# The q product of a fused attention block in plain float32, with its moving weights in pieces of 128 columns

## The chip, the core and the metric

The kernel runs on one core of a Trainium2 chip. The metric is the device time of one execution in microseconds (us), and lower is better. Engines are named as the profile names them: PE is TensorE (PEld its weight loads), DVE is VectorE, ACT is ScalarE, POOL is GpSimd, SP is SyncE, whose queue issues most DMAs.

## The reference

The program is one layer of a transformer over x of 4 x 2048 tokens with 512 features, all in float32. Attention is over the 16 heads of one token, not over the sequence:

```
x = x + attn(layernorm(x));  x = x + ffn(layernorm(x))
q = x @ Wq + bq                         # 512 -> 512, 16 heads of 32
kv = (x @ Wdown + bdown) @ Wup + bup    # 512 -> 128 -> 1024, split in k and v per head
q, k = rope(q), rope(k)
att = softmax(einsum('bthd,btgd->bthg', q, k) / sqrt(32))   # heads against heads
out = einsum('bthg,btgd->bthd', att, v) @ Wout + bout
ffn: 512 -> 64, each of the 64 through 16 relu units of its own, back to 512
```

Both heads' vectors of a product belong to the same token and are turned by the same angle, so the rotation drops out of the products and the kernel leaves it out.

## The kernel before

The 8192 tokens are 32 blocks of 256 (two tiles of 128 tokens). Four blocks are in flight: in step s, block s gets its latent, q, k and v; block s-1 its scores, softmax and head outputs; block s-2 its output product; block s-3 the feed-forward part; and block s+1 is normalised and transposed. The order of work on each engine is written out by hand in its step function, and semaphores tie the engines together. Steps 0 to 5 are unrolled, steps 6 to 29 are a hardware loop of two steps per turn, and the last steps and a tail are unrolled again.

PE's order in a step is: scores of s-1 (L1159), latent of s (L1173), transposes of the second layer norm's rows of s-3 (L1135, from out_tok), q product of the first tile (L1190), feed-forward input (L1201), q product of the second tile, k and v (L1233), output product (L1253), hidden sums (L1219), transposes of the normalised x of s+1 (L1135, from xn), head outputs (L1266), feed-forward output (L1280).

Large products run in float32r, a rounded form of float32. To keep precision, each operand is split into a rounded part and a remainder, and three passes are added up: high by high, high by low, low by high (PASSES). For the transposed x, ACT writes the rounded part from PSUM (copy_hi, L595 to L599, two instructions of 128x512, one per PSUM bank), and DVE subtracts it from PSUM for the remainder (split_lo, L823 to L829). The latent and the q product read both parts. The weights are split once at the start, ACT's rounded part in weights_high (L650), DVE's remainder in weights_low (L838); Wq is loaded into h_ffn's space for that. The q product (L1182 to L1192) of one tile is 12 matmuls: for each of three passes and four chunks of 128 features, 128x128 of the transposed x stand in the array and 512 columns of Wq move. Scores, head outputs, hidden sums and the transposes are in plain float32: the scores use 64x32 of the array at a time, the head outputs 32x32, the hidden sums 128x64 (one product per tile, in the two halves of the columns), each in its own place of the array.

ACT's order at the end of a step is: the rounded part of the hidden sums (g_high, L717), copy_hi of block s+1 (L770), the first layer norm's square sums (L643), the evacuation of the head outputs (L613), and in the next step the second layer norm's rows out_tok (L628), for which PE's transposes of out_tok wait. DVE's order there is: remainder of the hidden sums, remainder of the transposed x of s+1, output sum (L937), and then the next scores' maximum (L872).

Of the kernel before, what the change touches and what calls it, by code (L numbers as in the profile page):

```python
# [34 lines left out]
F32R = mybir.dt.float32r  # L35
# [26 lines left out]
def preln_block(nc, x, Wq, bq, Wdown, bdown, Wup, bup, Wout, bout,  # L62
# [11 lines left out]
    with ExitStack() as ctx:  # L74
        def sb(name, shape, dt=F32):
            return ctx.enter_context(nc.sbuf_tensor(name, shape, dt))

        def sem(name):
            return ctx.enter_context(nc.semaphore(name))


        wq = [sb(f"wq_{n}", [P, KC, D], F32R) for n in ("hi", "lo")]
        wd = [sb(f"wd_{n}", [P, KC, LAT], F32R) for n in ("hi", "lo")]
        wk = [sb(f"wk_{n}", [P, H, DH], F32R) for n in ("hi", "lo")]
        wv = [sb(f"wv_{n}", [P, H, DH], F32R) for n in ("hi", "lo")]
# [31 lines left out]
        rstd1 = sb("rstd1", [P, TILES])  # L117
        xn = sb("xn", [P, TILES, D])
        xT = [sb(f"xT_{n}", [P, KC, TOK], F32R) for n in ("hi", "lo")]
        lat = [sb(f"lat_{n}", [P, TOK], F32R) for n in ("hi", "lo")]  # L120
        lat_v = [sb(f"lat_v_{n}", [P, TILES, C, QUAD, R], F32R) for n in ("hi", "lo")]
        q_col = sb("q_col", [P, TILES, 32, H])
# [23 lines left out]
        out_tok = [sb(f"out_tok{i}", [P, TILES, D]) for i in range(2)]  # L146


        wq_raw = h_ffn[:, :, :].rearrange("p i t -> p (i t)").rearrange("p (c n) -> p c n", c=KC)
        wo_raw = [half[:, :, :, :, :].rearrange("p q c t d -> p (q c t d)").rearrange("p (c n) -> p c n", c=2)  # L150
                  for half in (o_quad, o_heads)]
        wu_raw = x1b[0][:, :, :].rearrange("p t d -> p (t d)").rearrange("p (h two d) -> p h two d", two=2, d=DH)
# [47 lines left out]
        xn_ready = sem("xn_ready")  # L200
        xT_done = sem("xT_done")
        xT_hi = sem("xT_hi")
        xT_split = sem("xT_split")
        lat_done = sem("lat_done")
        lat_hi = sem("lat_hi")
# [123 lines left out]
        def _(sp):  # L329
# [36 lines left out]
            def weight_in(i, raw, src):  # L366
                sp.dma_start(raw, src).then_inc(weights_in[i], 16)
# [2 lines left out]
            weight_in(1, wu_raw, Wup.rearrange("p (h two d) -> p h two d", two=2, d=DH))  # L370
            with nc.allow_non_contiguous_dma(reason="128 words, once"):
                sp.dma_start(bd_col[:, :], bdown.rearrange("(p a) -> p a", a=1)).then_inc(bd_in, 16)
            weight_in(2, wq_raw, Wq.rearrange("(c p) n -> p c n", p=P))
            sp.dma_start(x_tok[1][:, :, :], x_blocks[1]).then_inc(x_in[1], 16)
            b_kv = bup.rearrange("(a h two d) -> two a h d", a=1, two=2, d=DH)
            for row, src in zip(bias_rows, (bq.rearrange("(a h d) -> a h d", a=1, d=DH), b_kv[0], b_kv[1])):
# [51 lines left out]
        def weight_parts(part):  # L428

            return [(wd[part][:, :, :], wd_raw[:, :, :]), (wk[part][:, :, :], wu_raw[:, :, 0, :]),  # L430
                    (wv[part][:, :, :], wu_raw[:, :, 1, :]), (wq[part][:, :, :], wq_raw[:, :, :]),
                    (wo[part][:, 0:2, :], wo_raw[0]), (wo[part][:, 2:4, :], wo_raw[1]),
                    (wi[part][:, :, :, :], wi_raw[:, :, :].unsqueeze(2).to_broadcast([P, KC, 2, M])),
                    (w2o[part][:, :], w2_raw[:, :])]

        WEIGHT_OF = (0, 1, 1, 2, 3, 3, 4, 5)
        W_D, W_K, W_V, W_Q, W_O, W_I, W_2 = 1, 2, 3, 4, 6, 7, 8

        @block.gpsimd
        def _(pool):  # L440
# [153 lines left out]
        def _(act):  # L594
            def copy_hi(b, done, hi, ready, bank):  # L595

                for i in range(2):
                    wait_half(act, done, b, i)
                    nc.scalar.copy(hi[:, 2 * i:2 * i + 2].rearrange("p c t -> p (c t)"),  # L599
                                   ps[:, bank + i, :]).then_inc(ready, 1)  # L600

            def wait_half(eng, signal, b, i):

                eng.wait_ge(signal, b * 2 + (i + 1))

            def outputs_evacuated(b):

                if isinstance(b, int) and b == 0:
                    act.wait_ge(weights_lo, W_O)
                wait_block(act, o_moved, 16, b - 1)  # L610
                for t in range(TILES):
                    wait_half(act, o_done, b, t)
                    nc.scalar.copy(o_quad[:, :, :, t, :].rearrange("p q c j -> p c q j"),  # L613
                                   ps[:, BANK_O + t, :].rearrange("p (j c q) -> p c q j", c=KC, q=QUAD)
                                   ).then_inc(o_evacuated, 1)
# [34 lines left out]
            def weights_high(first, last):  # L650
                for n, (hi, raw) in list(enumerate(weight_parts(HI)))[first:last]:
                    act.wait_ge(weights_in[WEIGHT_OF[n]], 32 if WEIGHT_OF[n] in (3, 5) else 16)
                    nc.scalar.copy(hi, raw).then_inc(weights_hi, 1)
# [66 lines left out]
            def first_step():  # L720
                act.wait_ge(bd_in, 16)
                ln1_sums(1, 1)
                latent_hi(0)
                latent_v_hi(0)
                latent_v_lo(0)
                ln1_square_sums(1, 1)
                ln1_apply(1, 1)
                copy_hi(1, xT_done, xT[HI], xT_hi, BANK_XT)
                act.wait_ge(diag_zeroed, 2)
                wait_block(act, k_ready, 1, 0)  # L730
                keys_to_diagonal(act, range(QUAD // 2, QUAD))
                ln1_sums(2, 0)
                ln1_square_sums(2, 0)
                latent_hi(1)

            def step(s, par):
                if live(s - 3):
                    ln2_apply(s - 3, 1 - par)
                    copy_hi(s - 3, x2T_done, x2T[HI], x2T_hi, BANK_OT)
                if live(s - 1):  # L740
                    exps(s - 1, 0)
                if live(s) and not at(s, 1):
                    latent_hi(s)
                if live(s - 1):
                    exps(s - 1, 1)
                if live(s):
                    latent_v_hi(s)
                    latent_v_lo(s)
                if at(s, 1):
                    weights_high(W_Q, W_2)  # L750
                if at(s, 3):
                    act.wait_ge(tables_in, 16 * TABLE_DMAS)
                if live(s - 3):
                    ffn_input_biased(s - 3)
                    relus(s - 3, 0)
                if live(s - 2):
                    outputs_hi(s - 2)
                if live(s - 3):
                    relus(s - 3, 1)
                if live(s + 1):  # L760
                    ln1_apply(s + 1, 1 - par)
                if at(s, 1):
                    wait_block(act, p_turned, TILES, 0)
                    probs_to_diagonal(act, range(C // 2, C))
                if live(s + 2):
                    ln1_sums(s + 2, par)
                if live(s - 3):
                    g_high(s - 3)
                if live(s + 1):
                    copy_hi(s + 1, xT_done, xT[HI], xT_hi, BANK_XT)  # L770
                if live(s + 2):
                    ln1_square_sums(s + 2, par)
                if live(s - 1):
                    outputs_evacuated(s - 1)
# [35 lines left out]

            weights_high(0, W_V)
            ln1_of_first_block()
            copy_hi(0, xT_done, xT[HI], xT_hi, BANK_XT)
            weights_high(W_V, W_Q)
            run_steps(act, first_step, step, TAIL)
            tail(BLOCKS - 3, BLOCKS - 2, BLOCKS - 1)

# [1 line left out]
        def _(dve):  # L819
# [144 lines left out]
            def step_one():  # L964

                center_scores(0)
                sum_exps(0)
                invert_sums(0)
                turn(1, k_done, k_col, BANK_XT, k_turned)
                turn_probs(0)  # L970
                turn_v_rows(0)
                turn_v(1)
                turn(1, q_done, q_col, BANK_S, q_turned)
                split_lo(2, xT_hi, xT[HI], xT[LO], xT_split, BANK_XT)
                weights_low(W_Q, W_O)

            def step(s, par):
                if at(s, 1):
# [135 lines left out]
            ln1_apply_of_first_block()  # L1114
            weights_low(W_D, W_V)
            split_lo(0, xT_hi, xT[HI], xT[LO], xT_split, BANK_XT)
            weights_low(W_V, W_Q)
            run_steps(dve, first_step, step, TAIL)
            tail(BLOCKS - 3, BLOCKS - 2, BLOCKS - 1)

# [1 line left out]
        def _(pe):  # L1122
            def wait_half(signal, b, i):
                pe.wait_ge(signal, b * 2 + (i + 1))
# [42 lines left out]
            def latent(b):  # L1167

                weights(b, W_D)
                wait_block(pe, xT_split, 2, b)  # L1170
                for n, (a, w) in enumerate(PASSES):
                    for c in range(KC):
                        last = nc.tensor.matmul(ps[:, BANK_XT, 0:TOK], wd[w][:, c, :], xT[a][:, c, :],  # L1173
                                                start=(n + c == 0), stop=(n == 2 and c == KC - 1))
                last.then_inc(lat_done, 1)
# [5 lines left out]

            def q_product(b, t):  # L1182

                weights(b, W_Q)
                if live(b - 1):
                    wait_half(s_centered, b - 1, t)
                tok = slice(P * t, P * t + P)
                for n, (a, w) in enumerate(PASSES):
                    for c in range(KC):
                        last = nc.tensor.matmul(ps[:, BANK_S + t, :], xT[a][:, c, tok], wq[w][:, c, :],  # L1190
                                                start=(n + c == 0), stop=(n == 2 and c == KC - 1))
                last.then_inc(q_done, 1)  # L1192

            def ffn_input(b, *bank_users):
# [202 lines left out]
```

## Time and profile before

| | us |
|---|---|
| two runs: median (lowest to highest) | 851.72 (851.09 to 852.35) |
| the profiled execution: its time | 848.84 |
| the profiled execution: span of the profile | 847.0 |
| PE busy | 809.3 |
| DVE busy | 684.2 |
| POOL busy | 617.7 |
| ACT busy | 545.2 |

The profile comes from one execution. The span runs from its first instruction to its last. A busy time is the time in which an engine worked on anything; matmuls are pipelined, and their ends in the trace are modelled. A chain is followed back from the last instruction to what released each step of it.

### The profile page before, as it was taken

What the parts mean: (1) busy time and instruction counts of PE and PEld (TensorE: products, weight loads), DVE (VectorE), ACT (ScalarE), POOL (GpSimd) and SP (SyncE); (2) the same over time, 40 slices, a digit from 0 to 9 for tenths busy, and PEclk for the clock granted to TensorE, in tenths of its full rate; (3) what the DMA queues carried; (4) which work ended last, traced back from release to release, by engine and by line L of the source; (5) the groups of instructions that cost most, each with busy time, mean ns of one, the idle gap of its engine ahead of it and who ended that gap; (6) DMA issues with size and microseconds to landing.
All of it is one profiled execution on the core that took longest, in us unless ns stands there. A gap on an engine that the chain in (4) does not pass through costs nothing.

```text
span 847.0 us, 26414 instructions
## 1 busy us (share of the span) xinstructions
PE 809.3 (96%) x10504; PEld 682.8 (81%) x10504; DVE 684.2 (81%) x1026; ACT 545.2 (64%) x1142; POOL 617.7 (73%) x587
## 2 busy tenths in 40 slices
PE   3889999999999999999999999999999999999795
PEld 3667888888888888888888888888888888888674
DVE  5788888888788888788888878888878888887856
ACT  5556666677666667667666766666776666675343
POOL 4688787777778777778777777877777887776831
PEclk9999999999999999999999999999999999999999
DMA  8444443444443454453345444335444334534401
GB/s 239 136 139 135 129 132 114 149 157 139 152 130 118 111 161 140 151 154 110 113 138 160 135 152 134 113 110 161 143 148 155 114 116 129 161 112 130 136 14 75
DMA packets 58597, 113.16 MB, mean 134 GB/s; under 512 B 15936, under 2 KB 32320, under 8 KB 58560
## 3 DMA queue, kind: packets, MB, share of 16 engines
q1 hardware_dynamic: 58064, 111.86, 43.4%
q10 hardware_dynamic: 496, 0.79, 0.4%
q8 instruction: 26, 0.43, 0.2%
q14 instruction: 11, 0.09, 0.0%
HBM read 54.41 MB, written 33.03 MB: 103 GB/s over the span
## 4 chain that ended last, share of the span: by engine, by line
PE 89%; DVE 5%; POOL 2%; ACT 1%; DMA 1%; issue 1%; SPq 0%; ACTq 0%; DVEq 0%; POOLq 0%
PE ps L1253 20%; PE ps L1190 20%; PE ps L1233 10%; PE ps L1219 7%; PE ps L1266 7%; PE ps L1135 7%; PE ps L1201 5%; PE ps L1173 5%; PE ps L1159 5%; PE ps L1280 4%; DMA x_tok<-in_L_attn_x_dram 1%; DVE k_col L835 0%; DVE v_col L835 0%; DVE h_ffn L1043 0%; POOL v_col L466 0%
## 5 line engine op out<-in xcount | busy, mean ns | idle before, releaser
L674 ACT ACTIVATE h_ffn<-s_ffn,b_col,w_col 128x256 f32<-128x256 f32 x244 | 126.7, 590 | 4.8 <-issue 2.1
L511 POOL TENSOR_TENSOR prob<-prob,p_rsum 128x512 f32<-128x512 f32 x64 | 66.6, 1061 | 84.8 <-DVE p_rsum L892 84.8
L717 ACT ACTIVATE g_parts<-ps,b_col 64x128 fp32r<-64x128 f32 x62 | 22.5, 362 | 140.4 <-PE ps L1219 139.7
L520 POOL TENSOR_TENSOR oT_lo<-o_heads,oT_hi 128x512 fp32r<-128x512 f32 x60 | 76.6, 1300 | 42.2 <-ACT oT_hi L622 42.2
L835 DVE STREAM_TRANSPOSE k_col<-ps 128x512 f32<-128x512 f32 x64 | 64.0, 1078 | 24.3 <-PE ps L1233 24.3
L466 POOL TENSOR_TENSOR q_col<-q_col,bq_col 128x1024 f32<-128x1024 f32 x32 | 77.2, 2413 | 5.4 <-DVE q_col L835 5.4
L466 POOL TENSOR_TENSOR k_col<-k_col,bk_col 128x1024 f32<-128x1024 f32 x32 | 77.5, 2421 | 0.6 <-DVE k_col L835 0.6
L466 POOL TENSOR_TENSOR v_col<-v_col,bv_col 128x1024 f32<-128x1024 f32 x32 | 77.1, 2409 | 0.4 <-DVE v_col L835 0.4
L529 POOL TENSOR_TENSOR x_res<-x_res,bo_row 128x1024 f32<-128x1024 f32 x32 | 76.9, 2402 | 0.0
L537 POOL TENSOR_TENSOR x1b<-x,bo_row 128x1024 f32<-128x1024 f32 x31 | 74.0, 2388 | 0.0
L1190 PE MATMUL ps<-wq_hi,xT_hi 128*128 128x512 f32 x256 | 72.0, 403 | 0.1
L1253 PE MATMUL ps<-wo_hi,oT_hi 128*128 128x512 f32 x256 | 69.3, 393 | 2.3 <-issue 1.6
L1253 PE MATMUL ps<-wo_hi,oT_lo 128*128 128x512 f32 x256 | 69.2, 392 | 0.0
L1190 PE MATMUL ps<-wq_hi,xT_lo 128*128 128x512 f32 x256 | 69.2, 392 | 0.0
L1253 PE MATMUL ps<-wo_lo,oT_hi 128*128 128x512 f32 x256 | 68.9, 391 | 0.0
L1190 PE MATMUL ps<-wq_lo,xT_hi 128*128 128x512 f32 x256 | 68.9, 391 | 0.0
L835 DVE STREAM_TRANSPOSE q_col<-ps 128x512 f32<-128x512 f32 x64 | 67.0, 1049 | 2.2 <-PE ps L1190 2.2
L599 ACT CAST x2T_hi<-ps 128x512 fp32r<-128x512 f32 x64 | 34.4, 590 | 51.9 <-PE ps L1135 51.9
L1219 PEld LDWEIGHTS ps<-h_ffn,w_diag 128*64 128x64 f32 x992 | 53.6, 137 | 13.6 <-issue 10.7
L835 DVE STREAM_TRANSPOSE v_col<-ps 128x512 f32<-128x512 f32 x64 | 63.3, 1063 | 1.1
L1219 PE MATMUL ps<-h_ffn,w_diag 128*64 128x128 f32 x992 | 61.5, 277 | 2.5 <-DVE h_ffn L1047 2.5
L1266 PE MATMUL ps<-p_diag,v_rows 128*32 128x128 f32 x2048 | 62.5, 274 | 0.5 <-DMA p_diag<-pT 0.5
(155 smaller groups left out, 2131.8 us busy)
## 6 DMA issues: line engine op xcount, KB each, us to landing
x_tok<-in_L_attn_x_dram SPq DMA_DIRECT2D x32, 512.0 KB, 4.3
x_res<-in_L_attn_x_dram SPq DMA_DIRECT2D x32, 512.0 KB, 5.0
k_diag<-k_col SPq DMA_DIRECT2D x126, 128.0 KB, 2.4
o_dram<-o_quad SPq DMA_DIRECT2D x31, 512.0 KB, 2.7
o_heads<-o_dram SPq DMA_DIRECT2D x124, 128.0 KB, 3.0
out_dram<-out_tok SPq DMA_DIRECT2D x31, 512.0 KB, 3.4
p_diag<-pT SPq DMA_DIRECT2D x248, 32.0 KB, 1.9
h_ffn<-in_L_attn_Wq_dram SPq DMA_DIRECT2D x1, 1024.0 KB, 9.3
```

What stands on the lines that cost most here:

```text
L466: nc.gpsimd.tensor_tensor(v, v, bias_col[:, :].unsqueeze(1).to_broadcast([P, TILES * 32, H]), ALU.add).then_inc(ready, 1)
L511: nc.gpsimd.tensor_tensor(prob[:, t], prob[:, t], p_rsum[:, t, :].unsqueeze(2).to_broadcast([P, QUAD * R, H]), ALU.mult).then_inc(p_ready, 1)
L520: nc.gpsimd.tensor_tensor(of_tile(oT[LO], t), o_heads[:, :, :, t, :], of_tile(oT[HI], t).bitcast(F32), ALU.subtract).then_inc(oT_split, 1)
L529: nc.gpsimd.tensor_tensor(x_res[par][:, :, :], x_res[par][:, :, :], bo_row[:, :].unsqueeze(1).to_broadcast([P, TILES, D]), ALU.add).then_i ...
L537: nc.gpsimd.tensor_tensor(x1b[par][:, :, :], x1_sb[:, :, :], bo2_row[:, :].unsqueeze(1).to_broadcast([P, TILES, D]), ALU.add).then_inc(x1b ...
L674: last = nc.scalar.activation(h_sb[:, n, :], s_sb[:, :], ACT.Relu, bias=b1_col[:, n:n + 1], scale=w1_col[:, n:n + 1])
L835: nc.vector.transpose(col[:, t].rearrange("p j h -> p h j"), ps[:, bank + t, :].rearrange("p (h d) -> p h d", d=DH)).then_inc(turned, 1)
L1190: last = nc.tensor.matmul(ps[:, BANK_S + t, :], xT[a][:, c, tok], wq[w][:, c, :], start=(n + c == 0), stop=(n == 2 and c == KC - 1))
L1219: last = nc.tensor.matmul(ps[M * t:M * t + M, bank + t, 0:P], w2_diag[:, n, :], h_sb[:, n, P * t:P * t + P], start=(n == 0), stop=(n == HA ...
L1233: last = nc.tensor.matmul(ps[:, bank + t, :], lat[a][:, P * t:P * t + P], weight[w][:, :, :].rearrange("p h d -> p (h d)"), start=(n == 0) ...
L1253: last = nc.tensor.matmul(ps[:, BANK_S + t, :], oT[a][:, c, t].rearrange("p q j -> p (q j)"), wo[w][:, c, :], start=(n + c == 0), stop=(n ...
L1266: last = nc.tensor.matmul(ps[rows, BANK_O + t, :].rearrange("p (c r o h) -> p c r o h", c=C, o=2, h=H)[:, :, pair], v_rows[:, t, quad, pai ...
```

## The change

The q product no longer uses the split operands. ACT writes the transposed x to a new buffer xT_full in plain float32, and makes the rounded part from that buffer instead of from PSUM, with a wait for its own copy between. PE multiplies xT_full by Wq, which now has its own space and is neither rounded nor split; it waits for the weight's DMA and for the full copy. The moving side is cut in four pieces of 128 columns, each with its own accumulation over the four chunks: 16 products for a tile in place of 12, 32 for a block in place of 24. The latent keeps its three passes, and also waits for the full copy. The order numbers of the other weights move up by one.

```diff
-        wq = [sb(f"wq_{n}", [P, KC, D], F32R) for n in ("hi", "lo")]
+        wq = sb("wq", [P, KC, D])
+        xT_full = sb("xT_full", [P, KC, TOK])
...
-            weight_in(2, wq_raw, Wq.rearrange("(c p) n -> p c n", p=P))
+            weight_in(2, wq[:, :, :], Wq.rearrange("(c p) n -> p c n", p=P))
...
+            def copy_xT(b):
+
+                for i in range(2):
+                    full = xT_full[:, 2 * i:2 * i + 2].rearrange("p c t -> p (c t)")
+                    wait_half(act, xT_done, b, i)
+                    nc.scalar.copy(full, ps[:, BANK_XT + i, :]).then_inc(xT_copied, 1)
+                    wait_half(act, xT_copied, b, i)
+                    nc.scalar.copy(xT[HI][:, 2 * i:2 * i + 2].rearrange("p c t -> p (c t)"), full).then_inc(xT_hi, 1)
...
-                    copy_hi(s + 1, xT_done, xT[HI], xT_hi, BANK_XT)
+                    copy_xT(s + 1)
...
-            copy_hi(0, xT_done, xT[HI], xT_hi, BANK_XT)
-            weights_high(W_V, W_Q)
+            copy_xT(0)
...
-            weights_low(W_V, W_Q)
...
                 wait_block(pe, xT_split, 2, b)
+                wait_block(pe, xT_copied, 2, b)
...
             def q_product(b, t):
 
-                weights(b, W_Q)
+                if isinstance(b, int) and b == 0:
+                    pe.wait_ge(weights_in[2], 16)
+                wait_block(pe, xT_copied, 2, b)
                 if live(b - 1):
                     wait_half(s_centered, b - 1, t)
-                tok = slice(P * t, P * t + P)
-                for n, (a, w) in enumerate(PASSES):
+                for n in range(D // P):
+                    cols = slice(P * n, P * n + P)
                     for c in range(KC):
-                        last = nc.tensor.matmul(ps[:, BANK_S + t, :], xT[a][:, c, tok], wq[w][:, c, :],
-                                                start=(n + c == 0), stop=(n == 2 and c == KC - 1))
+                        last = nc.tensor.matmul(ps[:, BANK_S + t, cols], xT_full[:, c, P * t:P * t + P], wq[:, c, cols],
+                                                start=(c == 0), stop=(c == KC - 1))
                 last.then_inc(q_done, 1)
```

## Rows read from the trace of the kernel before

**Rows 1.** Page: busy time by engine, granted clock in 40 slices, chain by engine.

```profile
PE 809.3 (96%) x10504; PEld 682.8 (81%) x10504; DVE 684.2 (81%) x1026; ACT 545.2 (64%) x1142; POOL 617.7 (73%) x587
...
PEclk9999999999999999999999999999999999999999
...
PE 89%; DVE 5%; POOL 2%; ACT 1%; DMA 1%; issue 1%; SPq 0%; ACTq 0%; DVEq 0%; POOLq 0%
```

**Rows 2.** Chain of waits, 422 to 448 us: start, length, what.

```profile
424.84 2.77 PE ps L1190 x12
427.61 1.43 PE ps L1201 x12
429.04 2.75 PE ps L1190 x12
```

**Rows 3.** Groups by line and shape: count, busy us, mean ns, idle before.

```profile
L1266 PE MATMUL ps<-p_diag,v_rows 128*32 128x128 f32 x2048 | 62.5, 274 | 0.5 <-DMA p_diag<-pT 0.5
L1219 PE MATMUL ps<-h_ffn,w_diag 128*64 128x128 f32 x992 | 61.5, 277 | 2.5 <-DVE h_ffn L1047 2.5
...
L1219 PEld LDWEIGHTS ps<-h_ffn,w_diag 128*64 128x64 f32 x992 | 53.6, 137 | 13.6 <-issue 10.7 <-DVE h_ffn L1047 2.8
...
L599 ACT CAST xT_hi<-ps 128x512 fp32r<-128x512 f32 x64 | 34.6, 591 | 9.4 <-PE ps L1135 8.7
...
L1173 PE MATMUL ps<-xT_hi,wd_lo 128*128 128x256 f32 x128 | 20.3, 280 | 0.1
...
L1173 PEld LDWEIGHTS ps<-xT_hi,wd_lo 128*128 128x128 f32 x128 | 17.4, 192 | 0.2 <-issue 0.2
```

**Rows 4.** PE timeline in two narrow windows, at 440.00 and 442.95 us.

```profile
439.96 0.33 PE L1219 MATMUL ps<-h_ffn,w_diag 128*64 128x128 f32 x2
...
442.88 0.32 PE L1266 MATMUL ps<-p_diag,v_rows 128*32 128x128 f32 x4
```

**Rows 5.** PE timeline, 420 to 450 us: start, first start to last end.

```profile
423.81 1.03 PE L1135 MATMUL ps<-ident,out_tok 128*128 128x128 f32 x8
...
439.96 1.97 PE L1219 MATMUL ps<-h_ffn,w_diag 128*64 128x128 f32 x32
...
442.88 1.95 PE L1266 MATMUL ps<-p_diag,v_rows 128*32 128x128 f32 x64
...
448.33 0.62 PE L1173 MATMUL ps<-xT_lo,wd_hi 128*128 128x256 f32 x4
448.79 1.04 PE L1135 MATMUL ps<-ident,out_tok 128*128 128x128 f32 x8
```

**Rows 6.** ACT timeline, 442 to 448 us.

```profile
442.80 1.08 ACT L599 CAST xT_hi<-ps 128x512 fp32r<-128x512 f32 x2
443.90 0.72 ACT L643 ACTIVATE x_unread<-x_tok,neg_mean 128x512 uint8<-128x512 f32 x1
...
446.27 1.53 ACT L628 ACTIVATE out_tok<-x,shift,rstd 128x512 f32<-128x512 f32 x2
```

**Rows 7.** DVE timeline, 443 to 448 us.

```profile
443.47 1.29 DVE L827 TENSOR_TENSOR xT_lo<-ps,xT_hi 128x512 fp32r<-128x512 f32 x2
445.61 1.29 DVE L937 TENSOR_TENSOR out_tok<-ps,x1b 128x512 f32<-128x512 f32 x2 [0.85 <-PE ps L1280]
447.40 0.69 DVE L872 TENSOR_REDUCE s_max<-ps 128x32 f32<-128x512 f32 x1 [0.50 <-PE ps L1159]
```

**Rows 8.** Chain of waits in step 3, where PE waits for out_tok.

```profile
72.32 1.53 ACT out_tok L628 x2
...
73.90 1.09 PE ps L1135 x8
```

**Rows 9.** Timeline of the first 28 us.

```profile
13.06 1.90 ACT L653 CAST wq_hi<-h_ffn 128x2048 fp32r<-128x2048 f32 x1
...
14.04 1.20 PE L1173 MATMUL ps<-xT_hi,wd_hi 128*128 128x256 f32 x4 [1.49 <-DVE xT_lo L827]
...
27.62 0.74 PE L1173 MATMUL ps<-xT_hi,wd_hi 128*128 128x256 f32 x4 [0.17 <-DVE xT_lo L827]
```

More of the change, by code:

```diff
@@ L146, in preln_block @@
         out_tok = [sb(f"out_tok{i}", [P, TILES, D]) for i in range(2)]
-        wq_raw = h_ffn[:, :, :].rearrange("p i t -> p (i t)").rearrange("p (c n) -> p c n", c=KC)
         wo_raw = [half[:, :, :, :, :].rearrange("p q c t d -> p (q c t d)").rearrange("p (c n) -> p c n", c=2)
@@ L202, in preln_block @@
         xT_hi = sem("xT_hi")
+        xT_copied = sem("xT_copied")
         xT_split = sem("xT_split")
@@ L430, in weight_parts @@
             return [(wd[part][:, :, :], wd_raw[:, :, :]), (wk[part][:, :, :], wu_raw[:, :, 0, :]),
-                    (wv[part][:, :, :], wu_raw[:, :, 1, :]), (wq[part][:, :, :], wq_raw[:, :, :]),
+                    (wv[part][:, :, :], wu_raw[:, :, 1, :]),
                     (wo[part][:, 0:2, :], wo_raw[0]), (wo[part][:, 2:4, :], wo_raw[1]),
@@ L434, in weight_parts @@
                     (w2o[part][:, :], w2_raw[:, :])]
-        WEIGHT_OF = (0, 1, 1, 2, 3, 3, 4, 5)
-        W_D, W_K, W_V, W_Q, W_O, W_I, W_2 = 1, 2, 3, 4, 6, 7, 8
+        WEIGHT_OF = (0, 1, 1, 3, 3, 4, 5)
+        W_D, W_K, W_V, W_O, W_I, W_2 = 1, 2, 3, 5, 6, 7
         @block.gpsimd
@@ L727, in first_step @@
                 ln1_apply(1, 1)
-                copy_hi(1, xT_done, xT[HI], xT_hi, BANK_XT)
+                copy_xT(1)
                 act.wait_ge(diag_zeroed, 2)
@@ L749, in step @@
                 if at(s, 1):
-                    weights_high(W_Q, W_2)
+                    weights_high(W_V, W_2)
                 if at(s, 3):
@@ L974, in step_one @@
                 split_lo(2, xT_hi, xT[HI], xT[LO], xT_split, BANK_XT)
-                weights_low(W_Q, W_O)
+                weights_low(W_V, W_O)
             def step(s, par):
```

## The prediction

> **What bounds the kernel now.** I read the page first, then the chain of waits in the middle of the run, then the groups of instructions by line and shape, and last the timelines of single engines. The page shows PE busy for 96% of the span, with 89% of the chain that ended last on it, at a granted clock of nine tenths or more of 2.4 GHz in every slice [rows 1]. In the window of the chain the q product of one block is two stretches of 12 matmuls, 2.77 and 2.75 us, together 5.52 us, with nothing of another engine between them [rows 2]. One step lasts 24.98 us (the transposes of the second layer norm begin at 423.81 and again at 448.79 [rows 5]), so what PE needs more or less for a block in steady state comes straight into the time, 32 times. Before the change one matmul of 512 columns takes 5.52 / 24 = 230 ns.
>
> **Part 1, the products themselves.** The change removes 24 matmuls per block and adds 32 of 128 moving columns in plain float32. The question is what one of those costs. The trace holds float32 products already, none of them with 128 stationary columns. All of them are recorded twice: the hidden sums issue 16 per block and have 992 records for 31 blocks, the head outputs 32 per block and 2048 records for 32 blocks [rows 3]. So a product is two passes, and 32 products are 64 passes of 128 columns.
>
> A careless reading of the hidden sums takes 1.97 us for 16 products, 123 ns for each, and would make 32 products cost 3.9 us, a gain. It is wrong, because two of these products run side by side: each fills only 64 columns of the array, and at 439.96 two records lie within 0.33 us although one lasts 0.28 by itself. Of the head outputs, which fill 32x32 corners, four lie within 0.32 us [rows 3, 4]. Sixteen pairs in 1.97 us are (1.97 - 0.28) / 15 = 113 ns for a pass; sixteen fours in 1.95 us are 112 ns [rows 5]. The q product fills the array with each product (128x128 stationary), so nothing can run beside it and a pass costs the whole of this. A second sign says the same: a pass of 128 columns in float32 is drawn with 274 to 277 ns, like a float32r matmul of 256 columns with 280 [rows 3]. It streams at half the rate.
>
> Two rows bound the pass. The transposes (128x128 stationary, 128 float32 columns, one pass) run at (1.03 - 0.27) / 7 = 109 ns. The float32r matmuls of the latent (128 stationary columns, a load of 192 ns hidden behind each, 256 columns, thus as long a stream) run at (0.62 - 0.28) / 3 = 113 ns [rows 3, 5]. The one has the right stream, the other the right weight load; I take 111. 64 x 0.111 = 7.10 us against 5.52: **+1.58 us per block, +50.6 us** for 32 blocks (ends: 109 gives +1.46 and 46.6 us, 113 gives +1.71 and 54.8 us).
>
> The new loop loads stationary columns for every 128 moving ones where the old one had 512 to hide them. That loads hide behind streams of this length is seen at the latent. The Trainium skill says otherwise (TensorE: Matmul & The Clock Gate, "The mechanism"): a weight load overlaps a running matmul only where the row groups differ, which full-height products never do. The trace disagrees at the latent, where 192 ns of load and 107 of stream repeat every 113 ns; its price stands as a rival below.
>
> **Part 2, the copies on ACT.** copy_xT puts four dependent copies where two independent ones stood: a full copy from PSUM, a wait for it, the rounded copy from that. Two take 1.08 us now, one of them 0.59, so the second starts 0.49 after the first [rows 3, 6]. A wait on an instruction just ended costs about 0.05 (out_tok ends at 72.32 + 1.53 = 73.85, PE goes on at 73.90 [rows 8]). Four take 0.59 + 0.05 + 0.49 + 0.59 + 0.05 + 0.59 = 2.36 us, 1.28 more. ACT has 64% load, but not here: from 442.80 to the end of out_tok at 447.80 it has no gap [rows 6], so everything behind the copies comes 1.28 later: the square sums, the evacuation of the head outputs and out_tok, the normalised rows for which the transposes on PE wait. These start at 448.79 now, 0.99 after out_tok's end at 447.80. Then out_tok ends at 449.08, the transposes begin at 449.13: **a new wait of 0.34 us on PE** in each step of this pattern. The hardware loop covers steps 6 to 29, and I count steps 4 and 5 in: 26 x 0.34 = 8.8 us. Ends: nothing, if the copies overlap more than I think; 0.55 us a step (14.3 us) if PE's restart and a slower pair cost 0.2 more.
>
> Beside that the copies stay hidden. The rounded second half comes at 442.80 + 2.36 = 445.16, its remainder on DVE takes 0.65 and ends at about 445.9 where it now ends at 444.76; the sum behind it (1.29) moves from 445.61 to 445.9 and ends at 447.2, before the next scores' maximum at 447.40 [rows 7]. The latent that reads the remainder begins after 447.3, so 1.4 us are left. The evacuated head outputs leave for DRAM 1.28 later and are read a step later. PE's two new waits for the full copy ask for something that is done before the remainder, for which it waits anyway. SP and POOL get no new instruction, and the weight's DMA keeps its place in SP's queue. All else that hangs on the q product (its turn on DVE, the bias on POOL, the keys' DMA) moves together with PE's later work, and waits that were covered by PE's time are covered better.
>
> **Part 3, start.** The rounding of the weights (1.90 us on ACT at 13.06, and its twin on DVE) goes. But the first latent waits on xT_lo at 14.04, and the second at 27.62 again [rows 9]; there the four copies are on the path, up to 1.28 each. Against this, in the first steps DVE and POOL set the pace (they hold 7% of the chain [rows 1]) and part of a longer product lies beside them. Net between -1 and +2.6; I take +1.
>
> **Sum.** 50.6 + 8.8 + 1 = +60.4. On the profiled execution (848.84 us, span 847.0) that is 909.2; on the median of the runs, 851.72, it is 912.1. I forecast **912 us**, 7.1% slower.
>
> **Rivals.** (a) *The copies stay hidden*: if ACT finishes its four copies within the 0.95 us that are to spare, part 2 is nothing: 851.7 + 50.6 + 1 = 903. For it: the margin is decided by 0.3 us of my own adding up. Against: no gap on ACT anywhere behind the copies. 26%.
>
> (b) *Faster: a pass streams one column per cycle*, as the float32r matmuls do. Then a pass costs a quarter of one of these, 57.5 ns, 64 of them 3.68 us, 1.84 less than now: 851.7 - 58.9 + 8.8 + 1 = 803, PE still the busiest (DVE has 684 us, POOL 618). It decides if a pass takes less than (5.52 - 0.31) / 64 = 81 ns. For it: a cheap reading of the hidden sums, with their records spread evenly over the time. Against: the records that start in pairs and fours, and the drawn durations. The Trainium skill's rule for the spacing of warm matmuls (TensorE: Matmul & The Clock Gate, "Back-to-back issue gap": columns over 2.4 plus 2.5 ns, 56 ns at 128) belongs to this rival; the trace disagrees for float32, with 109 to 113. 5%.
>
> (c) *The weight loads come out from under the streams.* A load of 64 columns shows 137 ns, one of 128 shows 192 [rows 3], so 64 columns are 55 and 128 are 110 ns. 64 x (0.111 + 0.110) = 14.1 us per block, +8.6, and 851.7 + 276 + 10 = 1138. Against: the latent's 113 ns. 5%. The Trainium skill's own price for a load (TensorE: Matmul & The Clock Gate, "LDWEIGHTS": columns over 1.2, so 107 ns for 128) would make it much the same, an estimate.
>
> **How the numbers follow.** Forecast 62%, (a) 26%, (b) 5%, (c) 5%; 2% remain for a time within 2% of now, from causes not seen here. The range takes the forecast and (a) with the ends of parts 1 and 2: low 851.7 + 46.6 = 898, high 851.7 + 54.8 + 14.3 + 2.6 = 923. (b) and (c) stay outside, with some of the tails. A measurement of this kernel can tell about 2% from no change: faster by more 5% (b), within it 2%, slower by more 93%.
>
> **What would show it.** In the profile after: 64 records of the q product per block at 109 to 113 ns, none side by side, 3.5 to 3.6 us per stretch in the chain where 2.77 and 2.75 stand; ACT's copies taking about 2.4 us per step; a wait of PE's transposes for out_tok, some 0.3 us in about 26 steps; a step of 26.9 us where it has 24.98; the clock as before. The prediction is wrong if a stretch is shorter than 2.7 us or longer than 4, and part 2 is wrong if the step is 26.6 or less, with no wait for out_tok.

## The result and the profile after

The changed kernel takes 913.38 us (median of 2 runs, 913.22 to 913.55) against 851.72: ratio 1.0728, 95% interval 1.0702 to 1.0754, slower by 7.3%. The forecast was 912. The profiled execution took 913.22 us with a span of 911.4, so 64.4 us of span are to be accounted for (847.0 before). The page of after, engines, clock and chain:

```profile
PE 869.7 (95%) x11784; PEld 769.3 (84%) x11784; DVE 683.4 (75%) x1025; ACT 580.0 (64%) x1205; POOL 617.9 (68%) x587
...
PEclk9999999999999999999999999999999999999989
...
PE 71%; ACT 17%; issue 4%; DVE 4%; POOL 2%; DMA 1%; ACTq 1%; SPq 0%; DVEq 0%; POOLq 0%
```

Against [rows 1], PE has 60 us more work at the same clock. The share that moved is in the chain: ACT went from 1% to 17%. So ACT has become the bound of a part of the step although its load is still 64%. Where that is, the chain of one step of after tells (start, length, what):

```profile
426.93 0.60 ACT xT_full L612
...
429.84 0.89 ACT x_unread L653 x3
430.73 0.95 ACT o_quad L623 x2
431.69 1.43 ACT out_tok L638 x2
...
433.25 1.09 PE ps L1143 x8
434.34 3.57 PE ps L1201 x32
437.91 1.43 PE ps L1212 x12
439.34 3.57 PE ps L1201 x32
```

The q product stands with 3.57 us twice, 7.14 for a block, where [rows 2] has 2.77 and 2.75, together 5.52: 1.62 more. Ahead of it the chain runs through the whole series on ACT, from the copies to out_tok. PE's own timeline of that step:

```profile
433.25 1.09 PE L1143 MATMUL ps<-ident,out_tok 128*128 128x128 f32 x8 [0.17 <-ACT out_tok L638]
434.18 3.74 PE L1201 MATMUL ps<-wq,xT_full 128*128 128x128 f32 x32
...
460.16 1.09 PE L1143 MATMUL ps<-ident,out_tok 128*128 128x128 f32 x8
```

A pass costs (3.74 - 0.28) / 31 = 111.6 ns. From 433.25 to 460.16 a step is 26.91 us, where [rows 5] has 24.98. The bracket is the new wait. It reads too small, since the modelled end of the matmul before lies late: in the kernel before the transposes began at 448.79, 0.16 ahead of the modelled end of the latent (448.33 + 0.62 = 448.95 [rows 5]), and 0.17 + 0.16 are 0.33. The groups by line and shape carry the counts: 2048 records of the q product, 64 a block, each drawn with 276 ns, and each load with 193, much like [rows 3]:

```profile
L1201 PE MATMUL ps<-wq,xT_full 128*128 128x128 f32 x2048 | 239.8, 276 | 0.6 <-DVE prob L883 0.6
L1201 PEld LDWEIGHTS ps<-wq,xT_full 128*128 128x128 f32 x2048 | 235.2, 193 | 1.2 <-issue 0.8
```

ACT's timeline answers to [rows 6]:

```profile
426.93 0.59 ACT L612 COPY xT_full<-ps 128x512 f32<-128x512 f32 x1
427.55 0.62 ACT L614 CAST xT_hi<-xT_full 128x512 fp32r<-128x512 f32 x1
428.07 0.58 ACT L612 COPY xT_full<-ps 128x512 f32<-128x512 f32 x1
428.69 0.62 ACT L614 CAST xT_hi<-xT_full 128x512 fp32r<-128x512 f32 x1
429.21 0.72 ACT L653 ACTIVATE x_unread<-x_tok,neg_mean 128x512 uint8<-128x512 f32 x1
...
431.58 1.53 ACT L638 ACTIVATE out_tok<-x,shift,rstd 128x512 f32<-128x512 f32 x2
```

The four copies take from 426.93 to 429.31, 2.38 us, and ACT goes on without a gap until out_tok ends at 433.11; PE's transposes start 0.14 later.

The 64.4 us can be put in four parts by two marks, the latent of block 4 and that of block 31. The timeline of before has them here,

```profile
97.45 0.73 PE L1173 MATMUL ps<-xT_hi,wd_hi 128*128 128x256 f32 x4
...
772.34 0.74 PE L1173 MATMUL ps<-xT_hi,wd_hi 128*128 128x256 f32 x4
```

and that of after here:

```profile
108.06 0.73 PE L1182 MATMUL ps<-xT_hi,wd_hi 128*128 128x256 f32 x4
...
835.81 0.73 PE L1182 MATMUL ps<-xT_hi,wd_hi 128*128 128x256 f32 x4
```

- Products: 32 x 1.62 = 51.8 us.
- The loop's new wait: the 27 steps between the marks take 727.75 against 674.89 (26.95 and 25.00 each), thus 52.86 more, of which 27 x 1.62 = 43.74 are products; 9.1 are left, 0.34 a step.
- Start: the first mark is 10.61 later, of which 4 x 1.62 are products: +4.1.
- End: 64.4 - 63.47 (the second mark) - 1.62 = -0.7.

### The profile page after: what moved, and what is told of

It reads as the page before. It is cut to its first block, busy times and chain, and to the rows that moved or that the text cites. A ratio compares the mean times of both kernels' runs of the same rounds, so it can differ in the third digit from the quotient of the medians.

```text
span 911.4 us, 29107 instructions
## 1 busy us (share of the span) xinstructions
PE 869.7 (95%) x11784; PEld 769.3 (84%) x11784; DVE 683.4 (75%) x1025; ACT 580.0 (64%) x1205; POOL 617.9 (68%) x587
## 4 chain that ended last, share of the span: by engine, by line
PE 71%; ACT 17%; issue 4%; DVE 4%; POOL 2%; DMA 1%; ACTq 1%; SPq 0%; DVEq 0%; POOLq 0%
PE ps L1201 24%; PE ps L1264 19%; PE ps L1244 9%; PE ps L1230 6%; PE ps L1212 5%; ACT out_tok L638 4%; PE ps L1143 4%; ACT xT_full L612 3%; ACT x_unread L653 3%; ACT o_quad L623 3%; ACT xT_hi L614 2%; ACT g_parts L727 1%; PE ps L1182 1%; PE ps L1277 1%; DMA x1b<-in_L_attn_Wup_dram 1%
## 5 line engine op out<-in xcount | busy, mean ns | idle before, releaser
L1201 PE MATMUL ps<-wq,xT_full 128*128 128x128 f32 x2048 | 239.8, 276 | 0.6 <-DVE prob L883 0.6
L1201 PEld LDWEIGHTS ps<-wq,xT_full 128*128 128x128 f32 x2048 | 235.2, 193 | 1.2 <-issue 0.8
L836 DVE TENSOR_TENSOR xT_lo<-ps,xT_hi 128x512 fp32r<-128x512 f32 x64 | 44.1, 691 | 34.3 <-ACT xT_hi L614 34.3
L717 ACT ACTIVATE s_ffn<-ps,bi_col 128x256 f32<-128x256 f32 x31 | 14.7, 474 | 71.0 <-PE ps L1212 71.0
```

The source lines that it names most:

```text
L1201: last = nc.tensor.matmul(ps[:, BANK_S + t, cols], xT_full[:, c, P * t:P * t + P], wq[:, c, cols], start=(c == 0), stop=(c == KC - 1))
```

## The experiments

Each kernel was timed against the kernel before on the same chip. The theory is the prediction's: 64 passes that cost 111 ns each, since a float32 pass streams at half rate with its load hidden; four copies on ACT that PE waits for once a step; and a start whose excess was to be found.

**The copies alone**: the kernel before, with the four copies and the old q product; xT_full is written and not read.

```diff
-                    copy_hi(s + 1, xT_done, xT[HI], xT_hi, BANK_XT)
+                    copy_xT(s + 1)
```

> The kernel before, with the new copies on ACT (a full copy, then the rounded one from it) and the old q product; the full copy is read by nobody. Theory: PE's transposes of out_tok come to wait, 0.34 to 0.36 us in each of some 27 steps, and the start pays for copies on its path: step 25.3 us in place of 24.98, 851.7 + 9.5 + 1 to 3 = 862 to 865 us. Rival: the copies are hidden and what the change lost beside the products came from elsewhere: within 1 us of 851.7, step 24.98.

Measured: 863.52 us, ratio 1.0158 (1.0139 to 1.0176), a small change but clear of 1; between the same two marks a step takes 25.32 us, as expected. Its chain shows the same wait with the old products:

```profile
428.72 1.43 ACT out_tok L639 x2
430.16 0.04 issue
430.20 1.09 PE ps L1146 x8
431.30 2.75 PE ps L1201 x12
```

The copies make the wait by themselves; the product's length has no part in it. Its latent of block 4 begins at 99.27, 1.8 later than before, so the copies' part in the start is 1.8.

**The product alone**: the two copies of before, and the product reads the rounded x; x's remainder is left out of the q product.

```diff
-                        last = nc.tensor.matmul(ps[:, BANK_S + t, cols], xT_full[:, c, P * t:P * t + P], wq[:, c, cols],
+                        last = nc.tensor.matmul(ps[:, BANK_S + t, cols], xT[HI][:, c, P * t:P * t + P].bitcast(F32), wq[:, c, cols],
...
-                    copy_xT(s + 1)
+                    copy_hi(s + 1, xT_done, xT[HI], xT_hi, BANK_XT)
```

> The changed kernel with ACT's copies as they were before; the q product multiplies the rounded part of x in plain float32, so that x's remainder is left out of q. Theory: 1.62 us more per block for the products and no wait for out_tok: step 26.60 us, 851.7 + 51.8 + 0 to 3 for the start = 903 to 907 us. Rival: PE's wait in each step came from the longer products and not from the copies: step 26.96, 911 to 914 us.

Measured: 902.67 us, 1.0625 (1.0597 to 1.0652), step 26.63, no wait: a trifle under the 903 to 907 that were expected, and far from the rival's 911. That is the product's price, and the time that the prediction's rival (a) gave (903).

**Pieces of 512 columns**: a quarter of the products and loads, the same columns.

```diff
-                for n in range(D // P):
-                    cols = slice(P * n, P * n + P)
+                for n in range(1):
+                    cols = slice(0, D)
```

> The changed kernel with whole rows of 512 moving columns: 8 products for a block in place of 32, the same columns in all, a quarter of the weight loads. Theory (the stream sets the pace, two passes at half the rate of float32r): a pass takes 427 to 430 ns, 16 passes 6.85 us per block in place of 7.14, so 0.3 us less for 32 blocks, 902 to 906 us. Rival (the weight loads were what cost the 111 ns, and the stream less): a pass of 512 columns takes 215 to 230 ns, 3.6 us per block, 800 us or less.

Measured: 903.50 us, 1.063 (1.0608 to 1.0653). The chain:

```profile
454.96 3.44 PE ps L1201 x8
458.40 1.43 PE ps L1212 x12
459.83 3.44 PE ps L1201 x8
```

8 passes in 3.44 us are 430 ns each, 107.5 for 128 columns. With a quarter of the loads the stretch shortens by 0.13 only: the stream at half rate is the price, and the cutting adds 0.26 us a block.

**Pieces of 128 columns in float32r**: the kernel before, its three passes cut in four, 96 products a block, 48 a tile.

```diff
+                for m in range(D // P):
+                    cols = slice(P * m, P * m + P)
+                    for n, (a, w) in enumerate(PASSES):
+                        for c in range(KC):
+                            last = nc.tensor.matmul(ps[:, BANK_S + t, cols], xT[a][:, c, tok], wq[w][:, c, cols],
```

> The kernel before, its three float32r passes cut into pieces of 128 moving columns: 96 products for a block in place of 24, the same columns, four times the weight loads. Theory: a load of 128 columns takes about 107 ns and no stream of 57 ns can hide it, so each product takes 107 to 113 ns: 10.5 us per block, 5.0 more, 851.7 + 160 = 1012 us. Rival (the loads cost nothing at this length): 96 x 0.0575 = 5.5 us, 852 us.

Measured: 1021.03 us, 1.2004 (1.1928 to 1.2081). The two runs lie 12 us apart (1014.79 and 1027.28). In the profiled one, the slower, the second block's q pieces run 213 ns apart, at a granted clock of 0.50 between 50 and 60 us. Its later steps are the better measure, 30.22 us each, 5.2 more than before. The chain of one:

```profile
433.89 5.31 PE ps L1192 x48
439.20 1.48 PE ps L1203 x12
440.68 5.31 PE ps L1192 x48
```

5.31 / 48 = 110.6 ns a product, though a quarter of a 512 column float32r product (230 ns) is 57.5. So at 128 columns the loads alone set a floor near 111 ns, beside a float32 stream of 107.5. A limit for each instruction can't be the cause: of the head outputs, whose loads are 32 columns each, four passes with a load each go in 112 ns [rows 5]. The two costs lie side by side, and that they are nearly equal is why the prediction's 111 fitted under either. Were they in a row, this kernel would show about 110 + 57.5 = 168 ns. By the rule of the Trainium skill that the prediction weighed (TensorE: Matmul & The Clock Gate, "The mechanism"), a load overlaps a running matmul only where the row groups differ, which would put the two in a row here; the trace disagrees here too. The same section also lets a load be pulled ahead when it goes to the background weight buffer; the 110.6 ns fit that, but no run shows the buffer itself.

**Half the stationary columns**: each product becomes two, of 64 tokens each, that lie in different halves of the array.

```diff
+                        for h in range(2):
+                            rows = slice(M * h, M * h + M)
+                            last = nc.tensor.matmul(ps[rows, BANK_S + t, cols], xT_full[:, c, P * t + M * h:P * t + M * h + M],
```

> The changed kernel with each product split over two halves of 64 tokens, which stand in the two halves of the array's columns as in the hidden sums: 64 products with 128 passes per block. Theory (two such products run side by side, as the hidden sums were read): a pair of passes takes 109 to 113 ns as one does now, 7.0 to 7.2 us per block, 910 to 916 us. Rival (a product costs the same alone, whatever its width): 128 x 0.111 = 14.2 us per block, 1138 us; or, if passes of 64 stationary columns cost 59 ns by themselves, 7.6 us and 928 us with starts evenly spread.

Measured: 1007.22 us, 1.1834 (1.1805 to 1.1863). None of the expectations holds. Within their group the products do what the theory says: 64 records in 3.71 us, pairs at 111 ns. Most of the time is lost elsewhere, as PE's timeline shows:

```profile
470.05 0.94 PE L1167 MATMUL ps<-k_diag,q_col 64*32 64x64 f32 x47 [2.31 <-issue]
473.94 1.41 PE L1167 MATMUL ps<-k_diag,q_col 64*32 64x64 f32 x81 [2.95 <-issue]
475.28 1.22 PE L1182 MATMUL ps<-xT_hi,wd_hi 128*128 128x256 f32 x4
...
478.48 3.71 PE L1203 MATMUL ps<-wq,xT_full 128*64 128x128 f32 x64
```

PE stops twice in a turn of the hardware loop (two steps), once ahead of the scores and once after 47 of their 128 records, and no engine releases it. The trace has 11 such pairs, the first stop 1.9 to 2.5 us long and the second 2.5 to 3.6, together 57 us. They stand behind the 11 returns to the top of the loop, which has 12 turns. The keys are not what PE waits for: their DMAs were issued from 458.80 to 460.6, landed 2.4 us later, and the scores began at 470.05. Behind the stops the latent's first four products take 1.22 us where they take 0.73: the granted clock was 0.79 between 466 and 482, that is, at 1.2 GHz for a part of it. The page's queues point to what PE waited for; of this kernel:

```profile
q8 instruction: 133, 2.18, 0.9%
```

and of after:

```profile
q8 instruction: 29, 0.48, 0.2%
```

104 more packets of instructions; one turn, from 470 to 531 us, has 9. A new theory: the turn has grown by 2 x 64 matmul records and as many loads, and the code of a turn is fetched again.

**Half the stationary columns, first tile only**, half of that growth:

```diff
+                        for h in range(2 - t):
+                            width = M * (t + 1)
+                            rows = slice(M * h, M * h + width)
```

> As e4, but only the first tile's products are split over the halves of the columns: 48 products and 96 records per block, where e4 had 64 and 128. Theory (split products cost no time by themselves; e4's extra 94 us were waits for instructions, which its longer program on PE brought): the shorter program fetches fewer instructions while it runs, and most or all of the extra goes: 910 to 925 us, a step of 26.9 to 27.3. Rival (the split itself costs the time, in some way that the products' records do not show): half of the extra stays, 955 to 965 us.

Measured: 922.57 us, 1.0865 (1.0836 to 1.0893), step 27.22, as the theory expected. Its queue and its chain:

```profile
q8 instruction: 31, 0.51, 0.2%
```

```profile
438.51 3.64 PE ps L1204 x64
442.15 1.63 PE ps L1215 x12
443.78 3.57 PE ps L1204 x32
```

The split tile takes 3.64 us beside 3.57 for the whole one, the packets are down to 31 (6 of them between 200 and 850 us, as in after), and PE doesn't stop in the loop: most of the 94 us of the full split belong to the length of the turn and not to the halves. The halves are not quite free, though. The step is 0.27 us longer than that of after (27.22 for 26.95): 0.07 in the split group and 0.20 in the feed-forward input behind it (1.63 for 1.43). With both tiles split, steps outside the loop take 27.4 to 27.5 us, 0.5 more, so some 16 of the 94 us are the split's own. A turn of after has 736 matmul records and as many loads, this one 800, the full split 864: 1600 of these records fit and 1728 don't. The float32r pieces have 800 too, and 31 packets. The Trainium skill has the mechanism (Runtime: NRT & Kernel Launch, "Instruction fetch mechanics"): a taken branch to code outside the pages that the engine holds forces a fetch before execution goes on. The packets agree, and so does the place of the stops, behind the returns to the top; where exactly the border lies no run here shows.

**ACT's square sums later**: they leave the place between the copies and out_tok, and run behind the normalisation.

```diff
                     ln2_apply(s - 3, 1 - par)
+                    if live(s + 1):
+                        ln1_square_sums(s + 1, 1 - par)
...
-                if live(s + 2):
+                if live(s + 2) and not live(s - 2):
                     ln1_square_sums(s + 2, par)
```

> The changed kernel; ACT does the square sums of the first layer norm behind out_tok in place of ahead of it. Theory: out_tok ends 1.4 us earlier, PE's wait of 0.34 to 0.36 us per step goes and nothing else takes its place: step 26.60, 913.4 - 9.5 = 904 us. Rival: the square sums now delay the rounded copy of the second layer norm, and PE waits at the feed-forward input instead: 909 us or more.

Measured: 905.21 us, 1.064 (1.0603 to 1.0677), step 26.65, no wait. out_tok ends early enough and PE's chain closes:

```profile
427.41 1.58 PE ps L1184 x12
428.99 0.87 PE ps L1145 x8
429.87 3.57 PE ps L1203 x32
```

So the wait was ACT's order, not its load: the same instructions in another place cost PE nothing.

**The keys' DMAs first, in step 1.** The timeline of after's start has this, ACT's queue first, then PE:

```profile
31.04 1.23 ACTq L324 DMA_DIRECT2D k_diag<-k_col  x2
...
32.37 0.74 PE L1182 MATMUL ps<-xT_hi,wd_hi 128*128 128x256 f32 x4 [1.36 <-DVE xT_lo L836]
...
36.98 1.47 PE L1167 MATMUL ps<-k_diag,q_col 64*32 64x64 f32 x128 [2.95 <-issue]
```

ACT issues two of the four DMAs of the first keys behind the copies of the second block; before, they went out at 26.16,

```profile
26.16 1.26 ACTq L323 DMA_DIRECT2D k_diag<-k_col  x2
```

and the scores began at 29.34. PE stands for 2.95 us until they land. The experiment sends them ahead of the copies.

```diff
-                copy_xT(1)
                 act.wait_ge(diag_zeroed, 2)
                 wait_block(act, k_ready, 1, 0)
                 keys_to_diagonal(act, range(QUAD // 2, QUAD))
+                copy_xT(1)
```

> The changed kernel; in the first step alone ACT issues its two DMAs of the keys' diagonal ahead of the copies of block 1 and not behind them. Theory: the first scores waited 2.95 us for these DMAs, and the path through them set the start: 2 to 3 us less, 910 to 911.5 us. Rival: the bias on POOL and the first block's clock set the start anyway: less than 0.7 us of difference, 913 us.

Measured: 909.63 us, 1.0695 (1.0666 to 1.0723); the interval overlaps that of after, so the time alone leaves it open. The trace doesn't: the same scores begin at once,

```profile
34.01 1.48 PE L1167 MATMUL ps<-k_diag,q_col 64*32 64x64 f32 x128
```

the latent of block 4 begins at 103.59, 4.47 earlier, and the span is 907.5, 3.9 less. More than the wait is gone, since in after PE ran at the lower clock behind its stops. The windows view (length, busy us of PE, its load side, DVE, ACT, POOL, granted clock, DMA):

```profile
42.50:45.90 3.40, 3.38 (x10) 2.83 (x11) 3.37 (x5) 3.40 (x5) 2.11 (x3) 0.52 0.00 0
```

0.52, after two stops of 2.95 and 2.48 us: 1.2 GHz. The six value products took 2.83 us there and 1.67 in this experiment, 1.16 more. 2.95 + 1.16 = 4.1, and from the latent of block 1 to that of block 2 this kernel is 4.1 faster (21.47 for 25.57). The wait goes with the order. Whether the clock does is another matter, as the next experiment shows.

**Both orders**, keys first and square sums later (both edits above).

> The changed kernel with both of ACT's new orders (the keys' DMAs ahead of the copies in the first step, the square sums behind out_tok in all). Theory: the gains add, 913.4 - 9.5 - 2.5 = 901 to 902 us, still 50 us above the kernel before because the products' 51.8 stay. Rival: with the wait in the loop gone, the start is covered or the other way round: 904 us.

Measured: 903.16 us, 1.0608 (1.057 to 1.0647). It lies between the two expectations, and its interval overlaps that of the square sums alone: that the two gains add is not shown. The trace tells why. The wait for the keys is gone (the scores begin at 34.43, right behind the latent), and from block 1 to block 2 it takes 22.56 us where the square sums alone take 25.45: 2.9 less, the wait. But the clock fell all the same, after a single stop of 2.27 us. The windows view, as above:

```profile
40.00:44.00 4.00, 4.00 (x15) 3.45 (x16) 3.97 (x6) 4.00 (x6) 2.75 (x3) 0.57 0.00 0
```

With the keys first alone PE had stopped for 2.26 us at this place, and the granted clock was 1.00. So the order is worth the 2.9 us of the wait; why the clock fell in one of the two and not in the other, no run shows.

**Both orders, and pieces of 512 columns.**

> The changed kernel with both of ACT's new orders and whole rows of 512 moving columns, as in e8 and e3 together. Theory (three independent terms): 913.4 - 9.9 for the rows - 10.2 for the orders = 893 us, step 26.35; still slower than 850 by 43 us, because two passes at half rate for the whole product take 6.86 us where three at the full rate took 5.52. Rival (one of the two gains covers the other): 900 us or more.

Measured: 893.84 us, 1.0517 (1.0487 to 1.0546), step 26.35, as expected. This is the best form of the change that was tried, 20 us under after and still 5% slower than before: what it cannot mend is 2 x 3.44 us of float32 for a block in place of 5.52.

## Why the prediction was right, and where not

The 64.4 us of span against the 60.4 of the sum: the products brought 1.2 more than forecast, the wait 0.3, the start 3.1, and the end gave back 0.7. The medians came closer (913.38 against 912.1) by luck: the profiled execution of before, 848.84, lay 2.9 below its median, and that of after, 913.22, did not.

**Part 1** held. The pass measured 111.6 ns against 111, 1.62 us a block against 1.58, 51.8 us against 50.6. Its reasons hold as well: two passes a product (2048 records), nothing side by side, half rate (430 ns for 512 columns), loads hidden. What it had not seen is that the float32r product of 128 columns costs nearly the same, because of its load: the stream asks for 107.5 and the load for 110.6, and the pass lies a little above both. That the middle of 109 and 113 hit it is in part luck. The rivals (b) and (c) fell with it. The formula that the prediction sets beside (b), from the Trainium skill (TensorE: Matmul & The Clock Gate, "Back-to-back issue gap"), is there the gap of a matmul by itself; for a stream with a load for each matmul the same section has about 81 ns at 128 columns. The trace disagrees with that too: 110.6 ns in float32r, 111.6 in float32.

**Part 2** held in its mechanism and its size: copies 2.38 us against 2.36, a wait of PE for out_tok, 0.34 us as forecast. The step was 26.91 where the lines stand and 26.95 on average, against 26.9. The wait came in 27 steps in place of 26, 9.1 us against 8.8. Rival (a) fell; moving the square sums gives about its time, 905 for 903. The latent's cover was as said, too:

```profile
456.33 0.69 DVE L836 TENSOR_TENSOR xT_lo<-ps,xT_hi 128x512 fp32r<-128x512 f32 x1 [0.45 <-ACT xT_hi L614]
...
458.53 0.69 DVE L881 TENSOR_REDUCE s_max<-ps 128x32 f32<-128x512 f32 x1 [0.30 <-PE ps L1167]
```

The remainder ends at 457.02 and the latent begins at 458.44, 1.4 us later, as forecast.

**Part 3** is the term that missed: +1, at most +2.6, where the start cost +4.1 beside its products; the end gave 0.7 back. The step that failed is "there the four copies are on the path, up to 1.28 each": it priced the copies and not what stands behind them on the same engine. In the loop the prediction had named what follows the copies on ACT; in step 1 these are not sums but two DMAs that bring the first keys, and their landing sets the scores. They also landed later after issue: the view of that tile gives 2.4 us for each before, and up to 5.2 after. Why they took longer was not tried; the loads of x on SP's queue run in the same stretch, which is an argument and no more. That the order is the cause of the 2.95 us is shown: with the keys first the wait is gone, in all three experiments that have this order. The lower clock behind it is the rest, and its cause stays open, as the clock fell again in two of the three. What is left of the start is -0.3 with the keys first alone and +2.1 with both orders, both inside the -1 to +2.6 of the prediction. How much of it is the copies, 1.8 by themselves, the runs do not tell.

Another part of the start stays open. The first q product ran at half speed until about 22 us, as did the key products ahead of it:

```profile
19.46 0.63 PE L1244 MATMUL ps<-wk_hi,lat_hi 128*128 128x512 f32 x1
...
20.74 1.75 PE L1201 MATMUL ps<-wq,xT_full 128*128 128x128 f32 x8
```

8 passes in 1.75 us are 210 ns each, and the key products are 0.43 us apart, as in the stretch at 0.52, though the windows view gives a granted clock of 1.00 here. Before, the key products there were 230 ns apart, at full speed. With the second latent 4.75 us later (32.37 against 27.62), this is about 1.9 of it, beside 1.62 of product and 1.28 of copies. With the keys sent first it is the same at this place, and by block 4 the excess beyond the products is gone (6.14 us later than before, of which products 6.48). Why PE was slow here was not tried.

## What to carry to other kernels

Price a plain float32 product by its records: two passes, each twice as long for a column as float32r, and three float32r passes of 512 columns (690 ns) are then cheaper than one float32 product of as many columns (860). Cutting the moving side to 128 columns puts a floor of about 111 ns under each pass, in float32r as in float32, since a load of 128 stationary columns has to fit beneath. When an instruction is added to an engine that is not the bound, follow that engine's queue to the next thing that PE reads, in the loop and once more in the first step, where other instructions stand behind it; often a change of order gives the time back.

## What the runs showed of the hardware that was not expected

- A loop can outgrow what PE holds of its code. With 864 matmul records and 864 loads a turn PE stopped twice behind each return to the top, for 1.9 to 3.6 us; with 800 and 800 it never did. The sign is "issue" as releaser at the head of the turn, and the instruction queue's packets (133 against 29 to 31).
- A stop of PE can cost twice. After 2.95 and 2.48 us of idle time the granted clock was 0.52, and six products took 2.83 us in place of 1.67. After a single stop of 2.27 us it was 0.57 in one run, and after one of 2.26 us 1.00 in another.
- The granted clock can be too kind at the start: the windows view gives 1.00 from 17.9 to 25.0 us, where the first float32 passes took 210 ns, not 111, and float32r products of 512 columns 0.43 us, not 0.23. There the spacing of the records decides.
